# Where ScalarE evacuates two expert tiles: between two decays of the next unit instead of behind the third

### Which function is being tuned?

```python
# block 1 (d_inner 512, d_state 16, two branches)
xz = einsum('bld,ed->bel', layernorm(x), in_proj_w); x1, z = split(xz)
x1 = silu(causal_conv1d(x1))
# per branch: delta, B, C from x1
dA  = exp(delta * A)                 # "decay", one per channel and state
h   = dA_t * h + (delta*u*B)_t       # scan over time
y   = sum_n h * C + D*u;  y *= silu(z)
x   = x + (y1 - y2) @ out_proj_w.T
# block 2, each expert (hidden 512), on all tokens
h = gelu(tokens @ W1.T + B1)
o = h @ W2.T + B2
acc = acc + c[:, None] * o           # c: top-2 combine weights
```

### What was edited?

In the loop, the evacuations of a GELU unit (hidden tiles 2 and 3) are issued after the first decay of the next unit and before its second and third, and so also before the copy of the last states (`keep_last`). The GELU itself stays where it was. The evacuations of tiles 0 and 1 in the unit before stay where they were. The part behind the loop calls the same helpers in the same order as before.

```diff
+            def first_act(un, hbs, ph, g=g, at=()):
+                e, s = ffn_stage(un)
+                for hb in hbs:
+                    name = (*at, "w1", e, hb)
+                    ph.wait_full(act, name)
+                    ph.free(act.activation(g[:, hb, :], ph.tile(name)[:, :], ACT.Identity,
+                                           bias=b1[:, e, hb:hb + 1]), name)
+
             def ffn_act(un, ph, g=g, at=()):
                 e, s = ffn_stage(un)
                 if s < 2:
-                    for hb in (2 * s, 2 * s + 1):
-                        name = (*at, "w1", e, hb)
-                        ph.wait_full(act, name)
-                        ins = act.activation(g[:, hb, :], ph.tile(name)[:, :], ACT.Identity,
-                                             bias=b1[:, e, hb:hb + 1])
-                        ph.free(ins, name)
+                    first_act(un, (2 * s, 2 * s + 1), ph, g, at)
+                gelu_act(un, ph, g, at)
+
+            def gelu_act(un, ph, g=g, at=()):
+                e, s = ffn_stage(un)
                 if s == 1:
                     ph.wait_each_freed(act, [(*at, "w1", e, hb) for hb in range(HB)])
                     act.activation(g[:, :, :], g[:, :, :], ACT.Gelu).then_inc(g_done, 1)
...
                         decay(c, NG * un + DBANKS, NG - DBANKS)
-                        decay(nxt, NG * nun, DBANKS)
+                        decay(nxt, NG * nun, 1)
+                        if ffn_stage(un)[1] == 1:
+                            first_act(un, (2, 3), ph)
+                        decay(nxt, NG * nun + 1, DBANKS - 1)
                         keep_last(cc, pu)
...
-                        ffn_act(un, ph)
+                        if ffn_stage(un)[1] == 0:
+                            first_act(un, (0, 1), ph)
+                        gelu_act(un, ph)
```

### Where does the old version spend its time?

The page is one execution under the profiler, slowest core; times in us unless marked ns, Lnnn a source line. Parts: engine busy times, 40 slices in busy tenths (PEclk is TensorE's granted clock), DMA queues, the critical chain, the costliest instruction groups (busy, mean ns, idle before and its releaser), DMA issues.

```text
span 4486.7 us, 54534 instructions
## 1 busy us (share of the span) xinstructions
PE 3794.1 (85%) x13386; PEld 1904.3 (42%) x13386; DVE 3718.7 (83%) x4111; ACT 3105.1 (69%) x4810; POOL 3626.6 (81%) x1676
## 2 busy tenths in 40 slices
PE   4888888888888888889888888888878888888877
PEld 2444344444444344444444434444434444444444
DVE  5798888989898898989889898988989898898800
ACT  4777767677777767777676777777677676767633
POOL 3888888988889888988889888888889888897700
PEclk8999998999899998998899889998889898998988
DMA  5354444535444454544545354453535345363411
GB/s 128 100 135 108 119 118 117 142 103 135 104 124 120 121 134 111 135 107 109 125 117 146 99 133 109 114 133 103 147 104 143 96 119 129 102 150 99 119 47 47
DMA packets 210634, 521.90 MB, mean 116 GB/s; under 512 B 45914, under 2 KB 73186, under 8 KB 210116
## 3 DMA queue, kind: packets, MB, share of 16 engines
q1 hardware_dynamic: 210244, 517.63, 45.5%
HBM read 235.26 MB, written 11.67 MB: 55 GB/s over the span
## 4 chain that ended last, share of the span: by engine, by line
PE 45%; DVE 22%; issue 17%; ACT 11%; DMA 1%; SPq 1%; DVEq 1%; POOL 1%; ACTq 0%; POOLq 0%
PE bank L477 14%; PE bank L468 14%; DVE ring L847 12%; PE ybank L443 5%; PE bank L489 3%; PE bank L415 2%; DVE ring L830 2%; PE bank L407 2%; DVE bank L809 2%; ACT g L696 2%; ACT dA L681 2%; DVE acc L875 2%; PE bank L453 1%; PE bank L424 1%; ACT g L691 1%
## 5 line engine op out<-in xcount | busy, mean ns | idle before, releaser
L847 DVE TENSOR_TENSOR_SCAN ring<-dA,h,ring 128x512 f32<-128x512 f32 x2048 | 2484.6, 1264 | 460.8 <-ACT dA L681 436.1
L1055 POOL TENSOR_TENSOR ring<-ring,BC 128x1024 f32<-128x1024 f32 x1024 | 2217.2, 2182 | 514.8 <-DVE ring L847 514.3
L681 ACT ACTIVATE dA<-rep,Asc 128x512 f32<-128x512 f32 x2051 | 1364.5, 686 | 641.7 <-DVE ring L847 586.3
L1043 POOL TENSOR_TENSOR ring<-rep,BC 128x2048 f32<-128x2048 f32 x289 | 1309.7, 4532 | 73.2 <-DMA rep<-dd 55.8
L477 PE MATMUL bank<-w2b,g 128*128 128x256 f32 x4288 | 1142.8, 427 | 165.8 <-ACT g L696 140.8
L468 PE MATMUL bank<-tT,w1b 128*128 128x512 f32 x2208 | 1126.6, 653 | 159.7 <-DVE u L812 57.7
L477 PEld LDWEIGHTS bank<-w2b,g 128*128 128x128 f32 x4288 | 907.8, 217 | 498.9 <-issue 347.7
L468 PEld LDWEIGHTS bank<-tT,w1b 128*128 128x128 f32 x2208 | 425.8, 205 | 839.1 <-issue 652.9
L443 PE MATMUL ybank<-ring,sel 128*32 128x512 f32 x4096 | 609.9, 642 | 98.8 <-DVE zs L856 59.3
L691 ACT ACTIVATE g<-bank,b 128x512 f32<-128x512 f32 x536 | 356.4, 683 | 404.7 <-PE bank L468 403.2
L830 DVE TENSOR_TENSOR ring<-rep,bank 128x2048 f32<-128x2048 f32 x225 | 508.7, 2261 | 21.5 <-DMA rep<-dd 21.5
(11 more groups left out here) (117 smaller groups left out, 2301.1 us busy)
## 6 DMA issues: line engine op xcount, KB each, us to landing
rep<-dd SPq DMA_DIRECT2D x2064, 128.0 KB, 2.3
w1b<-in_w SPq DMA_DIRECT2D x138, 512.0 KB, 4.1
w2b<-in_w SPq DMA_DIRECT2D x138, 512.0 KB, 3.5
BC<-bc_rows SPq DMA_DIRECT2D x268, 256.0 KB, 7.4
xln<-in_x SPq DMA_DIRECT2D x18, 512.0 KB, 6.0
out<-acc SPq DMA_DIRECT2D x18, 512.0 KB, 5.6
x<-in_x SPq DMA_DIRECT2D x17, 512.0 KB, 6.8
bc_rows<-dbl SPq DMA_DIRECT2D x17, 128.0 KB, 2.3
```

What stands on the lines that cost most here:

```text
L681: act.activation(dA[DA_BANK[i]][:, :], rep[:, un // UG % 2, jj, 0, :], ACT.Exp, scale=Asc[:, a:a + 1]).then_inc(dA_done, 1)
L847: dve.tensor_tensor_scan(s, dA[DA_BANK[i]][:, :], s, h[:, k, i:i + 1], ALU.mult, ALU.add).then_inc(scan_done, 1)
L1043: pool.tensor_tensor(states(pu, 0, N4), rep[:, un // UG % 2, :, 1, :], row, ALU.mult).then_inc(b_pool, 1)
L1055: pool.tensor_tensor(products(pu, 2 * half, 2), states(pu, 2 * half, 2), row, ALU.mult).then_inc(hc_done, 1)
```

### How fast was the old version?

| | |
|---|---|
| median of 3 executions | 4488.6 us (4473.14 to 4488.85) |
| the profiled execution | 4488.56 us, span 4486.7 us |
| PE busy | 3794.1 us (85%) |
| DVE busy | 3718.7 us (83%) |
| POOL busy | 3626.6 us (81%) |
| ACT busy | 3105.1 us (69%) |
| chain that ended last | PE 45%, DVE 22%, issue 17%, ACT 11% |
| a decay (L681) | 686 ns, 2051 of them |
| a scan (L847) | 1264 ns, 2048 of them |
| an evacuation (L691) | 683 ns, 536 of them |
| the GELU (L696) | 1911 ns, 134 of them, with a table load of 1283 ns before and after |

### Did it help?

The changed kernel took 4542.95 us (median of 4, 4534.74 to 4548.36) beside 4485.0 us for the kernel before (4 runs, 4473.14 to 4488.85). That is inside the range of the forecast and on its likeliest side.

A forecast was written before the change was run, and what follows sets the result against it. No single engine bounds the loop (TensorE, VectorE, GpSimd each busy 81 to 85%). Per chunk 5 x 1.45 - 3 x 1.2 = +3.65 us, times 16 = +58, two thirds taken, +38: 4525 us, range 4455 to 4575.

The forecast's parts named there:

- In the late units about 1.45 us is added between bank and GELU: Late GELU units: two decays (2 x 0.69 us) and the last-states copy (0.1) stand behind ScalarE's wait, about 1.45 us.
- Five of the eight GELU units are late: In the chunk read, ScalarE waited for the second bank in five of eight GELU units, 0.89 to 4.39 us.
- Three are ready and gain 1.2 us each: In the three ready units, evacuations fill ScalarE's gaps between decays; GELU and fourth decay come up to 1.2 us earlier.
- Two thirds of the sum count: Of +58 us over 16 chunks, some lies off the chain where convolution and gating hold VectorE; two thirds, +38 us.
- undiminished sum: Late-unit costs less ready-unit gains, +3.65 us per chunk, times 16 chunks: +58 us if all of it counts.
- Two scans lose their early start: In late units, VectorE's two scans lose their early start as their decays move behind ScalarE's bank wait; no separate size.
- The way to the other side: Earlier GELU in ready units keeps TensorE ahead, more units become ready: about 4430 us; faster by over 0.5%, chance 0.25.

### Why the forecast of a slower kernel was right, and where its sum was off

**The main cause.** ScalarE works in order, so an evacuation that waits for TensorE holds up everything behind it. The change acts in eight of the 32 units of a chunk, the GELU units 1, 5, 9, ..., 29. A unit is four decays and four scans, and in these ScalarE also empties two banks of an expert's first product and ends with the GELU. In GELU units 5, 9, 13, 17 and 21 of every chunk TensorE fills the banks later than ScalarE asks for them. There the change put two decays and the copy of the last states behind that wait, and the GELU and the fourth decay start about 1.3 us later. With the change in these five units alone the kernel took 4532.2 us, 50 of the whole 59 us. With the old order and 1.3 us of idle copies in front of the GELU in the same units it took 4534.02 us beside 4488.73 us, a ratio of 1.0108 (+48 us) beside 1.0112 for the change there. So the delay alone makes the cost of these five units.

**"In the late units about 1.45 us is added between bank and GELU."** The forecast put the second and third decay and the copy of the last states behind the wait. Right in kind and slightly large: 1.25 to 1.31 us in four of the units, 1.42 in unit 9. The instructions overlap, so two decays and the copy take less than their durations added up. In unit 9 one more small operation stands in between, the exponential of the gate, which the forecast did not name: the change put it behind the wait too, and GpSimd waits for it 62.1 us in 17 waits, where it waited 0.3 us before. In the kernel with the idle copies it again waits 0.3 us, and that kernel is as slow, so no cost of it shows.

**"Five of the eight GELU units are late."** Late means that ScalarE waits for TensorE to fill a bank. Right for all 16 chunks, not just for the one that was read.

**"Three are ready and gain 1.2 us each."** The forecast took it that in units 1, 25 and 29 the evacuations fill gaps, so that the GELU and the fourth decay come earlier. This step failed. Unit 1 was already late in 7 of 16 chunks, and after the change in all; it gained nothing. In units 25 and 29 the GELU does end earlier, by 1.0 and 0.65 us, but the fourth scan starts only 0.24 and 0.64 us earlier. With the change in these two alone the kernel was 16 us faster, 0.5 us for each unit instead of 1.2. In unit 25 the time from the unit's last scan to the fourth of the next, 7.03 us, is VectorE's own work (it is idle for 0.03 us of it), and no decay can shorten it further. In unit 29 the second evacuation waits 0.3 us for TensorE, and TensorE can't use the earlier GELU: in all 16 chunks it waits for the DMA of its weights instead (in 7 before).

**"Two thirds of the sum count."** The forecast took two thirds of +58 us, because some of the delay lies off the chain. This factor was off too, and too large for the costs alone. The five late units promised 5 x 1.45 x 16 = 116 us and cost 50, which is 43%. Of the measured delay, 5 x 1.3 x 16 = 104 us, about half arrived. The gains promised 3 x 1.2 x 16 = 58 us; units 1, 25 and 29 together gave 6 us (ratio 0.9986, 0.997 to 1.0002). Two terms that were both too large stood against each other, so +38 us came near the measured +59. That the net came out better than its parts is luck, and so is that the undiminished sum, +58 us, is almost the measured figure.

**"Two scans lose their early start" as a part of the cost.** Not confirmed. With all three decays in hand and the same delay of the GELU, the kernel was as slow (ratio 1.0108, 1.0091 to 1.0126) as with one in hand (1.0112, 1.0089 to 1.0135). The two intervals leave room for some 13 us between them. VectorE waits for the fourth decay in either case, and that one stands behind the GELU.

**The way to the other side**, that an earlier GELU in the ready units lets TensorE catch up until more units are ready, did not happen. With the change in units 25 and 29 alone TensorE does wait less for banks that an evacuation frees (66.2 us in all, where it was 113.5), but the five late units were still late in 16 of 16 chunks.

**Where half of the delay went.** Part of it is regained between the GELU units. After unit 6 a chunk of the kernel with the five units changed is 1.0 us behind the kernel before, and after unit 9 it is 0.4 us ahead. Two pieces of this gain are a small comparison of VectorE in unit 9 (2.05 us before and 0.86 after, means of 15 chunks as all that follow; see the last section) and its wait for the logits just before (0.64 and 0.04 us). In units 12 and 17 the chunk gains about 1 us each, because VectorE's own waits there get shorter: those for decays fall from 1.48 to 0.99 us in unit 12 and from 1.65 to 0.61 in unit 17, and one of 0.37 us for TensorE in unit 12 goes. So part of the delay runs into waits that stood there anyway. Why these waits are as long as they are was not followed up. The separate parts, the five late units and the other three, sum to 44 us and the whole is 59 us. In the traces 14 us of such an excess lie in units 17 and 18 of 4 chunks, which were slow with the whole change and in no chunk with the five units alone; as this is one execution of each, whether the 15 us are an interaction of the parts or scatter stays open.

The table loads around the GELU are the same before and after. The Trainium skill, "ScalarE: Activation LUTs", What ACT_TABLE_LOAD costs, gives 1283 ns for a load and about 1380 ns of drain more for each switch. The traces agree with the first number (1.28 us). They do not with the second: from the end of the evacuation to the start of the GELU only 1.31 to 1.37 us pass before the change, load included. The measurement decides.

### What carries over to other kernels?

Before an operation is moved forward in an in-order engine, read for each place in the loop what the engine sat idle for in front of it: where it waits for its producer, the move puts the wait ahead of work that was ready. Here the same move gave 0.35% in the two places without a wait and cost 1.1% in the five with one, so a position-dependent order is better than a uniform one. A delay that recurs in every chunk reached the end at about half its size here (50 of 104 us), and the earlier GELU in the two ready units gave 16 of 26 us, so count neither in full, and count them apart.

### What did the runs show of the hardware?

A VectorE comparison of 128x64 (eq<-iota,i) took 2.22 us in one trace and 0.93 us in the other. It ends with a GpSimd multiply both times. VectorE and GpSimd before:

```profile
2236.79 2.22 DVE L911 TENSOR_TENSOR eq<-iota,i 128x64 f32<-128x64 f32 x1
```

```profile
2234.60 4.33 POOL L1055 TENSOR_TENSOR ring<-ring,BC 128x1024 f32<-128x1024 f32 x2
```

and after:

```profile
2263.35 0.93 DVE L925 TENSOR_TENSOR eq<-iota,i 128x64 f32<-128x64 f32 x1
```

```profile
2262.02 2.18 POOL L1069 TENSOR_TENSOR ring<-ring,BC 128x1024 f32<-128x1024 f32 x1
```

Before, the multiply ends at 2238.93 us and the comparison at 2239.01; after, at 2264.20 and 2264.28, 0.08 us apart each time. The comparison took about 2.2 us in 14 of 16 chunks before and under 1 us in all 16 after, which gives back up to 1.3 us per chunk: the delayed VectorE meets the multiply near its end instead of at its start. No run isolated this. By the Trainium skill, "SBUF — State Buffer", SBUF: two separate sides, VectorE (with two inputs from SBUF) and GpSimd share a port pair that one of them holds for a whole instruction; the traces agree with that.

The sixteen small logits products took 3.58 us before (2231.86 to 2235.44) in the ninth chunk and 2.36 us after. The table of stretches gives the granted clock, in the column behind POOL: 0.50 in the first of these stretches before, all of it at the lower level, 1.2 GHz, and 0.80 after, most of it at 2.4 GHz.

```profile
2231.80:2235.40 3.60, 3.54 (x17) 3.55 (x17) 2.93 (x3) 2.45 (x5) 3.60 (x2) 0.50 0.00 0
2235.40:2240.60 5.20, 5.18 (x9) 1.95 (x8) 5.01 (x18) 1.34 (x4) 3.73 (x3) 0.70 0.57 132
```

```profile
2259.20:2261.60 2.40, 2.34 (x17) 2.34 (x17) 2.40 (x3) 1.73 (x3) 2.40 (x1) 0.80 0.00 0
2261.60:2268.20 6.60, 6.52 (x9) 2.38 (x8) 6.10 (x20) 2.10 (x6) 6.37 (x5) 0.56 0.48 111
```

TensorE had been idle for 2.25 us before them in the first case and 3.23 us in the second. The lower clock then falls on the eight expert products behind them (0.56 against 0.70), and both groups together take 8.7 us before and 8.9 us after. So this pair makes no difference between the kernels.

Over the whole span the clock does differ a little: the mean granted clock is 0.903 before and 0.898 after. It shows in the products behind the GELU, which are as many as before and take 58 us more. The rows of the two pages, before and after:

```profile
L477 PE MATMUL bank<-w2b,g 128*128 128x256 f32 x4288 | 1142.8, 427 | 165.8 <-ACT g L696 140.8
```

```profile
L477 PE MATMUL bank<-w2b,g 128*128 128x256 f32 x4288 | 1201.1, 443 | 286.6 <-ACT g L705 219.4
```

The largest part, about half, comes in unit 21. There TensorE was idle for 1.24 us before the sixteen products and did them in 3.69 us at a granted clock of 1.00 (2.4 GHz) in the kernel before; after the change it was idle for 2.50 us and took 5.46 us at 0.69, part of the time at 1.2 GHz (means of 14 chunks; in the ninth chunk it took 3.69 us after 2.50 us of idle time too). With the old order and four idle copies the same row has 1211.8 us, so the slower products come with the later GELU, not with the order. With the change in units 25 and 29 alone it has 1131.2 us. How much of the 59 us passes through the clock no run isolated: behind unit 21 VectorE's lag does not grow in the next four units, and TensorE's total busy time fell, from 3794.1 to 3774.1 us.
